# Rows of maxima and of reciprocals made by transfers instead of matmuls, queries halved by GpSimd, last values moved within the chunk

**Profile.** How to read it: one execution, slowest core, us unless ns; L and a number is a source line. 1 busy time by engine, 2 the same in 40 slices (tenths; PEclk the granted TensorE clock), 3 DMA queues, 4 the chain that set the end, 5 groups by cost and what they waited for, 6 DMA issues and landing times. The chain is left out here.

```text
span 2498.8 us, 89332 instructions; the slowest of 8 cores (2492.9 to 2498.8 us)
## 1 busy us (share of the span) xinstructions
PE 2336.4 (94%) x38823; PEld 1495.4 (60%) x38823; DVE 2185.9 (87%) x3633; ACT 1909.9 (76%) x3461; POOL 1289.2 (52%) x866
## 2 busy tenths in 40 slices
PE   5899999999999999999995877999999999999997
PEld 2456666666666666666763543666666666666666
DVE  6899999999999999999996968999999999999952
ACT  4677888888888878887772335888888888888894
POOL 5479999999999999999993730000000000000000
PEclk7899999999999999999996996999999999999997
DMA  3000000000000000000000000000000000000000
GB/s 98 2 3 2 3 3 3 3 3 3 3 2 3 2 3 3 2 3 3 2 3 1 1 1 1 2 2 2 3 3 2 3 3 2 3 2 3 2 2 11
DMA packets 2201, 12.45 MB, mean 5 GB/s; under 512 B 400, under 2 KB 912, under 8 KB 1680
## 3 DMA queue, kind: packets, MB, share of 16 engines
q1 hardware_dynamic: 1520, 5.26, 0.8%
q10 hardware_dynamic: 288, 1.47, 0.2%
HBM read 3.83 MB, written 0.59 MB: 2 GB/s over the span
## 5 line engine op out<-in xcount | busy, mean ns | idle before, releaser
L1158 PE MATMUL ps<-probs,arena 64*64 64x256 f32 x20736 | 1854.9, 377 | 2.8 <-ACT obuf L775 2.8
L794 ACT ACTIVATE probs<-ps 128x512 f32<-128x512 f32 x2592 | 1506.7, 601 | 258.1 <-PE ps L1199 137.8
L1158 PEld LDWEIGHTS ps<-probs,arena 64*64 64x64 f32 x20736 | 978.3, 133 | 345.9 <-issue 18.9
L1593 DVE TENSOR_REDUCE mxp<-ps 128x1 f32<-128x512 f32 x1632 | 1054.4, 687 | 53.7 <-PE ps L1139 52.1
L1139 PE MATMUL ps<-arena,QA 64*64 64x512 f16 x5032 | 941.9, 375 | 36.9 <-DVE mxp L1593 16.4
L1199 PE MATMUL ps<-QA,arena 64*64 64x512 f16 x5184 | 795.7, 380 | 1.4 <-ACT probs L794 0.3
L1569 DVE TENSOR_TENSOR acc<-acc,probs 128x432 f32<-128x432 f32 (+1 forms) x612 | 615.8, 1006 | 3.3
L628 POOL TENSOR_TENSOR acc_odd<-acc_odd,probs 128x592 f32<-128x592 f32 (+1 forms) x288 | 501.3, 1741 | 45.8 <-ACT probs L794 45.0
L628 POOL TENSOR_TENSOR acc<-acc,probs 128x592 f32<-128x592 f32 (+1 forms) x288 | 491.7, 1707 | 45.8 <-ACT probs L794 41.1
L1268 PE MATMUL ps<-QA,arena 64*64 64x512 f16 x2592 | 496.3, 379 | 3.5 <-ACT probs L794 2.2
L1199 PE MATMUL ps<-QB,arena 64*64 64x512 f16 x2592 | 495.2, 377 | 0.0
(11 more groups left out here) (192 smaller groups left out, 1304.9 us busy)
## 6 DMA issues: line engine op xcount, KB each, us to landing
X<-image SPq DMA_DIRECT2D x3, 768.0 KB, 14.5
KX<-arena SPq DMA_DIRECT2D x4, 384.0 KB, 4.4
par<-params ACTq DMA_DIRECT2D x1, 1200.5 KB, 14.7
out_dram<-arena SPq DMA_DIRECT2D x4, 144.0 KB, 2.0
KX<-arena SPq DMA_DIRECT2D x1, 352.0 KB, 3.5
KX<-arena SPq DMA_DIRECT2D x1, 320.0 KB, 4.5
par<-params ACTq DMA_DIRECT2D x1, 235.5 KB, 8.8
arena<-X SPq DMA_DIRECT2D x2, 24.0 KB, 1.8
```

The source lines that it names most:

```text
L794: act.activation(tprobs[:, g % TSLOTS, :], ps[:, SBANKS[g % len(SBANKS)], :], ACT.Exp).then_inc(tile_probs, 1)
L1158: mm = pe.matmul(ps[side(half), SUMS[r], 0:QC // 2], VX[side(r), i, :], tprobs[side(r), g % TSLOTS, at(half * QC // 2, QC // 2)], start=i ...
L1593: dve.tensor_reduce(mxp[:, cg % 2, qt, at(HV * kc + e, 1)], bank_of("max", cg, v, e), AX.X, ALU.max).then_inc(max_taken[b], 1)
```

**Timings so far.**

- time, median of 3 runs: 2498.67 us
- the profiled execution: own time, span: 2500.65 us, 2498.8 us
- cores: 2492.9 to 2498.8 us, granted TensorE clock 0.964 to 0.966
- PE busy: 2336.4 us (94%)
- DVE busy: 2185.9 us (87%)
- ACT busy: 1909.9 us (76%)
- POOL busy: 1289.2 us (52%)
- attention 0's chunks, about: 70 to 1316 us
- attention 1's chunks, about: 1530 to 2450 us

**Reference program.**

```python
# layer 0: non-local attention, x is (2, 64, 96, 96), n = 9216
f = einsum('bnc,bcm->bnm', theta(x), phi(x)); y = softmax(f) @ g(x); x = bn(conv1x1(y, w)) + x
# layer 1: 3x3 filter with weights from x, leaky ReLU, 1x9 convolution, + x
# layer 2: attention with 8-row queries and keys, 32-row values
s = einsum('bki,bkj->bij', f, g); A = softmax(s); o = einsum('bcj,bij->bci', h, A); x = gamma * (Wv o + bv) + x
# layer 3: group norm, gated scans along both axes, + x
```

**Patch.** The row of maxima, negated, is written by 8 transfers of SyncE from the column `mx16` straight into the queries' extra row; `max_row`, the identity in f16 and ScalarE's `shift` go. In all but the last chunk of each attention the sums of a query go by 4 transfers into a column, VectorE's reciprocals by 4 into a row, and 2 transfers spread that over 64 rows each; the matmuls of `denominators` and the spread stay for the last chunk alone. In attention 0 two matmuls sum `dsum` by a block of ones instead. In attention 1 ScalarE copies the queries to f32, and GpSimd makes the f16 values and their remainder, which VectorE did before. The last tile's values come first in the next chunk's first slot. The division and the bias are moved to later pairs.

```diff
-FOLD_AT, DIVIDE_AT, FINISH_AT, MAXIMA_AT = 4, 12, 17, 30
-DENOMINATOR_AT, RECIPROCAL_AT, SPREAD_AT, COPY_AT, BIAS_AT = (7, 4), (8, 5), (9, 7), (10, 8), (15, 12)
-ROUND_AT, ROW_AT, SHIFT_AT, JOIN_AT = 1, (31, 30), (32, 31), 2
+FOLD_AT, DIVIDE_AT, FINISH_AT, MAXIMA_AT = 4, 17, 22, 30
+OUT_AT, COPY_AT, RECIPROCAL_AT, BIAS_AT = (7, 4), (8, 5), (12, 7), (20, 16)
+ROUND_AT, JOIN_AT = 1, 2
...
+            def shift(cg):
+                sp.wait_ge(max_final, cg + 1)
+                if cg < LCH:
+                    sp.wait_ge(qs_zeroed, 1)
+                    wait(sp, tile_scores, 2 * TILES * (cg - 1))
+                else:
+                    sp.wait_ge(q_ready, cg + 1)
+                rows = QS[:, cg % HV, :] if cg < LCH else QA[:, cg % QBUF, :]
+                for i in range(HV):
+                    r = C * i + SHIFT_ROW
+                    for qt in range(QT):
+                        sp.dma_start(rows[r:r + 1, qt * P:(qt + 1) * P], mx16[:, qt:qt + 1]).then_inc(shift_ready, 16)
...
+            def reciprocals(cg):
+                n = cg - cg // LCH
+                if cg < LCH:
+                    sp.wait_ge(out_taken, cg + 1)
+                    source, first = quotient, 0
+                else:
+                    sp.wait_ge(o_joined, cg + 1)
+                    source, first = osb, HEADS[1]
+                for i in range(HV):
+                    r = C * i + first
+                    for t in range(QT // HV):
+                        sp.dma_start(rsum[:, i * HV + t:i * HV + t + 1], source[r:r + 1, t * P:(t + 1) * P]).then_inc(rsum_in, 16)
+                sp.wait_ge(rcol_ready, cg + 1)
+                wait(sp, rden_in, SPREAD * n)
+                for qt in range(QT):
+                    sp.dma_start(recip_row[0:1, qt * P:(qt + 1) * P], rcol[:, qt:qt + 1]).then_inc(rrow_in, 16)
+                sp.wait_ge(rrow_in, BY_QUERY * (n + 1))
+                wait(sp, divided, cg)
+                for i in range(HV):
+                    half = recip_row[0:1, i * QC // 2:(i + 1) * QC // 2]
+                    sp.dma_start(rden[side(i), :], half.unsqueeze(1).broadcast_to([1, C, QC // 2])).then_inc(rden_in, 16)
+            shift(0)
+            for cg in range(LCH):
+                if cg > 0:
+                    reciprocals(cg - 1)
+                if cg < LCH - 1:
+                    shift(cg + 1)
...
+            shift(LCH)
+            for cg in range(LCH, 2 * LCH):
+                if cg > LCH:
+                    reciprocals(cg - 1)
+                if cg < 2 * LCH - 1:
+                    shift(cg + 1)
...
                 pool.wait_ge(out_taken, cg + 1)
-                pool.tensor_tensor(quotient[:, QC // 2:QC], quotient[:, QC // 2:QC], quotient[:, 0:QC // 2], ALU.mult).then_inc(divided, 1)
+                if not last_of(cg):
+                    pool.wait_ge(rden_in, SPREAD * (cg + 1 - cg // LCH))
+                by = quotient[:, 0:QC // 2] if last_of(cg) else rden[:, :]
+                pool.tensor_tensor(quotient[:, QC // 2:QC], quotient[:, QC // 2:QC], by, ALU.mult).then_inc(divided, 1)
...
+            def halve_queries(cg):
+                queries = QA[:, cg % QBUF, :]
+                pool.wait_ge(q_hi, cg + 1)
+                wait(pool, tile_scores, 2 * TILES * (cg - 2))
+                pool.tensor_scalar(queries, q32[:, :], col("q_lo"), None, ALU.mult).then_inc(q_upper, 1)
+                pool.wait_ge(q_upper, cg - LCH + 1)
+                pool.tensor_tensor(queries, q32[:, :], queries, ALU.subtract).then_inc(q_ready, 1)
...
                 wait(act, added, cg)
-                act.activation(quotient[:, :], bank_of("spread", cg), ACT.Copy).then_inc(out_taken, 1)
+                if last_of(cg):
+                    act.wait_ge(rden_ps, cg // LCH + 1)
+                    act.activation(quotient[:, :], bank_of("spread", cg), ACT.Copy).then_inc(out_taken, 1)
+                    return
+                act.wait_ge(proj_out, cg + 2)
+                here = slice(0 if cg < LCH else QC // 2, QC)
+                act.activation(quotient[:, here], bank_of("out", cg)[:, here], ACT.Copy).then_inc(out_taken, 1)
...
                 def round_queries(cg):
                     act.wait_ge(q_ps, 2 * (cg + 1))
-                    wait(act, tile_scores, 2 * TILES * (cg - 2))
-                    act.activation(QA[:, cg % QBUF, :], bank_of("queries", cg), ACT.Identity, scale=col("q_lo"), bias=col("q2_lo")).then_inc(q_hi, 1)
-                def shift(cg):
-                    act.wait_ge(mrow_ready, cg + 1)
-                    for row in (SHIFT_ROW, SHIFT_ROW + C):
-                        ins = act.activation(QA[row:row + 1, cg % QBUF, :], bank_of("row", cg)[row:row + 1, :], ACT.Copy, scale=-1.0)
-                    ins.then_inc(shift_ready, 1)
+                    act.wait_ge(q_ready, cg)
+                    act.activation(q32[:, :], bank_of("queries", cg), ACT.Identity, bias=col("q2")).then_inc(q_hi, 1)
...
-                return {"queries": (q_ready, cg + 1), "den": (rcol_ready, cg + 1), "row": (shift_ready, cg + 1),
-                        "spread": (out_taken, cg + 1), "bias": (sbc_taken, 1)}[kind]
+                return {"queries": (q_hi if cg >= LCH else q_ready, cg + 1), "den": (rcol_ready, cg + 1), 
+                        "spread": (out_taken, cg + 1), "out": (out_taken, cg + 1), "bias": (sbc_taken, 1)}[kind]
...
-            def max_row(cg):
-                pe.wait_ge(max_final, cg + 1)
-                bank = claim("row", cg)
-                for qt in range(QT):
-                    for i in range(HV):
-                        mm = pe.matmul(bank[side(i), qt * P:(qt + 1) * P], mx16[:, qt:qt + 1].broadcast_to([P, C]), ident16[:, :],
-                                       start=True, stop=True)
-                mm.then_inc(mrow_ready, 1)
...
                 if g % TILES == 0:
-                    pe.wait_ge(shift_ready, g // TILES + 1)
+                    pe.wait_ge(shift_ready, SHIFTED * (g // TILES + 1))
...
+            def project_out(cg):
+                if cg < LCH:
+                    pe.wait_ge(dsum_ready, cg + 2)
+                pe.wait_ge(o_joined, cg + 1)
+                bank = claim("out", cg)
+                if cg < LCH:
+                    for i in range(HV):
+                        pe.matmul(bank[side(i), 0:QC // 2], ones[:, 0:C], dsum[:, at(i * QC // 2, QC // 2)], start=True, stop=True)
+                for i in range(HV):
+                    mm = pe.matmul(bank[side(i), QC // 2:QC], wt(f"ww{i}" if cg < LCH else f"wv{i}"), osb, start=True,
+                                   stop=True)
+                mm.then_inc(proj_out, 1)
...
                         p, t = divmod(i, HV)
                         g = cg * TILES + i
                         ahead = g + SAHEAD < LCH * TILES
+                        if i == 0 and g > 0:
+                            values(g - 1)
                         if ahead:
                             product(g + SAHEAD, 0)
                         maxima_of(cg, p, 1 - t)
                         if ahead:
                             product(g + SAHEAD, 1)
-                        if g > 0:
+                        if i > 0:
...
                             continue
-                        if not first:
-                            if p == DENOMINATOR_AT[0]:
-                                denominators(cg - 1)
-                            if p == SPREAD_AT[0]:
-                                project_out_and_spread(cg - 1)
-                        if p == ROW_AT[0] and not last:
-                            max_row(cg + 1)
+                        if p == OUT_AT[0] and not first:
+                            project_out(cg - 1)
...
+                        if i == 0 and not first:
+                            values(begin - 1)
...
                             scores(begin + i + SAHEAD)
                         maxima_of(cg, p, 1 - t)
-                        if i > 0 or not first:
+                        if i > 0:
                             values(begin + i - 1)
                         if i == 0 and cg < 2 * LCH - 2:
                             project_queries(1, cg + 2)
-                        if t == 1 and not first:
-                            if p == DENOMINATOR_AT[1]:
-                                denominators(cg - 1)
-                            if p == SPREAD_AT[1]:
-                                project_out_and_spread(cg - 1)
-                        if t == 1 and p == ROW_AT[1] and not last:
-                            max_row(cg + 1)
+                        if t == 1 and p == OUT_AT[1] and not first:
+                            project_out(cg - 1)
...
-                dve.wait_ge(d_ready, cg + 1)
-                dve.reciprocal(rcol[:, :], bank_of("den", cg)[:, 0:QT]).then_inc(rcol_ready, 1)
+                if last_of(cg):
+                    dve.wait_ge(d_ready, cg // LCH + 1)
+                    dve.reciprocal(rcol[:, :], bank_of("den", cg)[:, 0:QT]).then_inc(rcol_ready, 1)
+                else:
```

(85 more changed lines are left out.)

**Effect.** New time over old: 1.0694, so slower.

The changed kernel is slower: 1.0694 times the time of the kernel before (95% interval 1.0643 to 1.0746). Five runs took 2668.44 to 2900.19 us, median 2690.58 us; in some executions of any of these kernels the cores of a die run longer at a lower clock, and the ratios leave those out where the medians don't. The profiled execution has a span of 2682.8 us on its slowest core, core 2, where the kernel before had 2498.8 us on core 5.

A forecast was written before the change was run, and what follows sets the result against it. TensorE was taken to bound both attention stages. Gains of 17 x 2.1 + 17 x 1.0 = 53 us, less 8 us at the starts, plus a few us back, made about 49 us: 2449 us, range 2424 to 2481.

The forecast's parts named there:

- the strongest way to a slower kernel: At chunk starts: eight transfers take over 10 us and TensorE stands still; slower by over 0.2% had chance 0.12.
- The step that failed: Row of maxima: eight transfers of 128 single elements start at pair 28 and must land before pair 35.
- The price of a late landing: At each chunk's start TensorE would stand 3 us, in each of 34 chunks, making 2550 us.
- Less work per chunk for TensorE: Matmuls and a wait removed: 1.0 us gained per chunk in attention 0, 2.1 us in attention 1, 17 chunks each.
- The starts: Start of either attention: nothing hides the first row's transfers or GpSimd's two passes; 8 us lost for both.
- The rival causes: From the experiments: reciprocals' transfers, GpSimd's passes or the values' order cost the time; 2600 us or more, no chance given.

**Why the prediction was wrong.**

The forecast was 2449 us (2424 to 2481), faster by 2%; the change is 7% slower. The mechanism that it named as the strongest way to a slower kernel, transfers that land too late and a TensorE that stands at each chunk's start, is the one that happened.

**What decided it.** The change writes the row of the next chunk's maxima, which its first scores need, by eight small transfers instead of matmuls. They take 12 us from the first issue to the last landing, and TensorE has 8 us of work left when they start. So it stands at every chunk's start: on core 5 (72.4 - 15.6) / 17 = 3.3 us in attention 0 and (85.9 - 17.0) / 17 = 4.1 us in attention 1, without the first chunk of each. With the row made by matmuls again and all else of the change kept, the kernel took 0.9899 times the time before (0.9813 to 0.9986); with the transfers kept and the maxima taken four pairs earlier, 0.9846 times (0.9745 to 0.9948); with the row by transfers as the only change, 1.0813 times (1.0677 to 1.0949). That is the main cause, shown in both directions.

**The step that failed.** The forecast let the eight transfers land between pair 28 and pair 35 of a chunk's 36 pairs of tiles, about 10 us in attention 1, put no wait into its sum, and gave the whole side of a slower kernel 12%. No row of the kernel before carried that: its smallest transfers moved 24 KB each, in 64 pieces of 384 bytes, and landed in 1.8 us. What was missing: SyncE spends 0.6 to 0.7 us on each issue, so 5 us pass before the last of eight starts; the last transfer then took 7 us to land; and TensorE had 8.1 us left at the boundary that was followed, not 10. With the column and the row in f32 the transfers landed in 2.0 us each, 7.1 us after the first issue for all eight, and that version took 0.9792 times the time before (0.961 to 0.9974); it leaves out the subtraction of the maxima, and its row goes to a tile of its own, which was not tried apart. So in this kernel the 2-byte element is what made the row late, and the number of transfers with it: with four of the eight, the other half of the row left out, it took 0.9805 times. The Trainium skill, in "DMA: Bandwidth & Descriptors", section "Anatomy of one DMA — SWDGE (gpsimd) path", gives about 2.0 us fixed for a transfer that GpSimd issues and puts most of it down to the confirmation of the last write. The f32 transfers here, issued by SyncE, agree with it at 2.0 us; those of 2-byte elements differ, at 2.8 us for the first and up to 7.6 us for the last, and the measurement decides.

**The price of a late landing.** The forecast priced a late landing at 3 us in each of 34 chunks, 2550 us. Waits of 3.3 and 4.1 us cost 71.3 - 67.0 = 4.3 us and 55.5 - 49.3 = 6.2 us per chunk, against the kernel with the same transfers four pairs earlier. That is 17 x 10.5 = 179 us instead of 102. The remainder beyond the wait is about what TensorE's clock costs: on core 5 it was granted 0.50 for 54 us in the chunks of attention 0 and for 75 us in those of attention 1, behind 33 of the 34 waits, which is 3.2 and 4.4 us per chunk. By an estimate from these rows, half of that is lost, 1.6 and 2.2 us, against 1.0 and 2.1 us measured beyond the waits. The forecast's price had no such term.

On cores 2 and 3 above all, the granted clock stays at 0.81 for 160 us, twice, from 11 to 14 us after a wait on, which adds 45 us to the slowest core; on core 5, whose clock shows no 0.81, the span grew from 2498.8 to 2637.6 us, by 5.6%. The Trainium skill, "TensorE: Matmul & The Clock Gate", Part 1, describes a limiter that takes a whole die to 13/16 of the clock once three of its cores run dense matmuls. The 0.81 agrees in size; but here the cores of a die show it in pairs and for different times, and in the profile of the kernel before all eight cores show 1.00 throughout the chunks. The waits don't explain it alone. In three other runs of the kernel before a pair of cores ran at a mean of 0.953 instead of 0.965 and took 21 to 27 us longer, and with the row made by matmuls again cores 6 and 7 fell to 0.81 in the last chunk of attention 0, from 1276 to 1301 us. What brings it on isn't shown, nor whether the waits make it more frequent.

**The gains that were forecast.** Less work per chunk for TensorE was forecast as 1.0 us in attention 0 and 2.1 us in attention 1. With the waits removed by the earlier maxima, chunks take 67.0 instead of 68.6 us and 49.3 instead of 51.3 us: 1.6 and 2.1 us. This part of the sum held, in attention 0 with 0.6 us more per chunk than forecast; its terms were not measured one by one. In it is a cost of about 1 us per chunk of attention 1 that the forecast did not have: TensorE's scores wait for ScalarE, whose bias waits for the division of the reciprocals that the transfers bring.

**The starts.** The loss there was put at 8 us for both attentions. The first row's maxima are ready at 69.0 us and the first scores begin at 80.9 us, 12 us later, where the kernel before took 3 us; at attention 1 it is 12 us against 2 us. GpSimd's two passes hold the first maxima's matmuls for 3.7 us instead of 1.7 us. Together that is about 21 us, 13 more than forecast. It doesn't account for all of the distance from 2449 to the 2471 us of the kernel with the maxima taken earlier: on core 5 its last chunk of attention 0 took 78.4 instead of 72.8 us and its first chunk of attention 1 67.4 instead of 62.0 us. These 11 us were in no term either, and their cause was not followed up. With the gain of the chunks, 17 x 1.6 + 17 x 2.1 = 63 us, less 21 and 11 us, 31 us are left; core 5's span shows 29.9 (2498.8 to 2468.9).

**The rival causes.** The reciprocals' transfers run beside the tiles, 10 to 12 us from the first reciprocal to 64 rows, and no wait of TensorE ends with one of them; they reach it only through GpSimd and ScalarE, with the 1 us per chunk above. They, GpSimd's halving and the early last values are in all the kernels that came out faster; what each gives alone was not tried.

**What to carry to other kernels.**

A transfer that turns a column into a row pays off only if its whole train fits: issues times the issue time, plus the landing of the last, against the work that is left before its reader. Here that was 7 steps of 0.7 us and 7 us for the last, 12 us against 8 us. The same transfers started four pairs earlier turned a loss of 7% into a gain of 1.5% (0.5 to 2.6%). And when a wait falls on TensorE, add what its clock costs afterwards: 3.3 to 4.1 us of standing cost 4.3 to 6.2 us.

**What the runs showed of the hardware.**

- 128 single elements between partitions and a row landed in 2.0 us at 4 bytes and in 2.8 to 7.6 us at 2 bytes, the later the more of them ran behind one another (median 4.3 us with four, 6.0 us with eight). With eight, the last packet of either kind starts 6.5 to 6.7 us after the first issue; the difference lies behind it, 0.6 against 5.3 us until the landing. What makes it so was not tried.
- SyncE issues such a small transfer every 0.64 us in the median (0.70 us in the mean), and each shows 0.60 us in the trace.
- A wait of TensorE of 2.5 to 5.4 us in a stream of matmuls was followed within a few us by 3.4 or 6.8 us at 1.2 GHz, in 33 of 34 cases on core 5. The chunks of the kernel before, which have no such wait, show 1.00.
- Some 12 us after one of its waits a core fell to a granted clock of 0.81 and stayed there for 160 us, though TensorE was busy for 78.6 of 80 us in it; another core, after its wait for the same row, had 0.50 for 3.4 us and then 1.00. The cores did so in pairs, and pairs of cores had a lower clock in some runs of the kernel before too.
